# Softmax attention: masks of the maximum added on VectorE, masked exponentials of the first layer zeroed by index on GpSimd

### What is the reference?

```python
# L0: sliding window of 128
rel = jnp.arange(S)[:, None] - jnp.arange(S)[None, :]
mask = jnp.where((rel >= 0) & (rel < 128), 0.0, -1e30)
scores = jnp.einsum('bhqd,bhkd->bhqk', q, k) / sqrt(8) + mask
attn = jax.nn.softmax(scores, axis=-1)
y = jnp.einsum('bhqk,bhkd->bhqd', attn, v)          # then y @ Wo.T
# L2: chunks of 64
blk = idx // 64 * 64; qb = blk[:, None]; kb = blk[None, :]
masked = (qb >= kb) & (idx[None, :] - idx[:, None] - 2 * (kb - qb) >= 1)
scores = jnp.where(masked, -jnp.inf, scores)        # softmax, values, projection as above
```

### What does the change do?

VectorE's reduction of the maximum becomes one instruction that adds a mask from SBUF (f32) to the scores in PSUM and takes the maximum, in both layers; the sum is written back over the scores. TensorE forms no masks for the maximum any more. In the first layer TensorE also forms none for the exponentials: ScalarE takes the exponential of unmasked scores, and GpSimd then sets the elements outside the window to zero in place, by two index selections a slot; the product with the values waits for GpSimd in place of ScalarE. In the third layer the masks of the exponentials stay on TensorE.

```diff
@@ -594,7 +594,7 @@
     if windowed:
-        MASKS, MAX_MASK, EXP_MASK = 6, [(0, 1), (1, 0)], [(4, 0), (3, 1)]
+        MASKS = 6
         max_slots = [[(0, 0, 2, 0, 0, 1, [(0, 0)]), (1, 0, 2, 256, 0, 2, [(1, 256), (0, 384)])],
                      [(2, 1, 2, 0, 1, 2, [(1, 0), (0, 128)]), (3, 2, 2, 256, 2, 2, [(1, 256), (0, 384)])]]
         exp_slots = [[(0, 0, 2, 0, 0, 2, [(0, 0), (1, 128)]), (1, 1, 2, 256, 1, 2, [(0, 256), (1, 384)])],
@@ -611,6 +611,7 @@
     N = SLOTS * GH
     NP = 8
     NSE = 3
+    MASKED = 2 if windowed else 4
     NV = N // GH
@@ -669,6 +670,7 @@
         qm_st = [sb(f"qm_st{i}", [P, CH], F32R) for i in range(2)]
         k_st = [sb(f"k_st{i}", [P, CH], F32R) for i in range(2)]
         k_head = [sb(f"k_head{g}", [P, GH, CH], F32R) for g in range(GROUPS)]
+        max_mask = sb("max_mask", [P, MASKED, P])
         mx = sb("mx", [P, HEADS, NB])
         m_rest = sb("m_rest", [P, NB, GH])
         m_stage = sb("m_stage", [P, NB, P], BF16)
@@ -684,7 +686,7 @@
         BANK = {b: ps(f"bank_{b}", [P, CH]) for b in "AB"}
         A, B = BANK["A"], BANK["B"]
-        masks_loaded, zeroed = sem("masks_loaded"), sem("zeroed")
+        masks_loaded, zeroed, mask_made = sem("masks_loaded"), sem("zeroed"), sem("mask_made")
         full = {b: sem(f"full_{b}") for b in "AB"}
         free = {b: sem(f"free_{b}") for b in "AB"}
         norm = Norm(nc, ctx, net, name, shared=(full["B"], free["B"]), gate=gate)
@@ -693,6 +695,7 @@
         smax_full, smax_read = sem("smax_full"), sem("smax_read")
         m_stepped, m_staged = sem("m_stepped"), sem("m_staged")
         sexp_full, exp_done, pv_done = sem("sexp_full"), sem("exp_done"), sem("pv_done")
+        probs_kept = sem("probs_kept") if windowed else exp_done
         ot_read, rden_ready, attn_hi = sem("ot_read"), sem("rden_ready"), sem("attn_hi")
         bias_ready, v_ready = sem("bias_ready"), sem("v_ready")
@@ -752,8 +755,30 @@
                     for layer, part in WEIGHTS[1:]:
                         pool.dma_start(net.raw[layer][:], net.dram[layer][part]).then_inc(net.raw_loaded[layer], 16)
+                def keep_allowed(c, g, s):
+
+                    pool.wait_ge(exp_done, (c * GROUPS + g) * N + s + 1)
+                    if not isinstance(c, int):
+                        settle(pool, net)
+                    tile = probs[(g * N + s) % NP]
+                    if s < GH:
+                        two = tile[:].rearrange("p (n h k) -> p n h k", h=2, k=P)
+                        own, past = two[:, :, 0, :], two[:, :, 1, :]
+                    else:
+                        own, past = tile[:, P:3 * P].rearrange("p (n k) -> p n k", k=P), tile[:, 3 * P:].unsqueeze(1)
+                    pool.affine_select(own, own, [[0, 2], [1, P]], ALU.is_ge, 0.0, base=0, channel_multiplier=-1)
+                    pool.affine_select(past, past, [[0, past.shape[1]], [-1, P]], ALU.is_gt, 0.0, base=0,
+                                       channel_multiplier=1).then_inc(probs_kept, 1)
+
+                def windowed_body(c, lag, more):
+                    for g in range(GROUPS):
+                        for s in range(N):
+                            keep_allowed(c, g, s)
+                            if g == 2 and s == AT_START + 2 and lag is not None:
+                                norm.pool_root(pool, lag)
+
                 if gate is None:
-                    each(pool, lambda c: norm.pool_root(pool, c))
+                    chunks(pool, lambda: None, windowed_body, lambda: norm.pool_root(pool, NC - 1), first=FIRST)
                 else:
                     gate.pool_begin(pool)
                     norm.pool_root(pool, 0)
@@ -781,13 +806,6 @@
                         mm = pe.transpose(B[:, j * P:(j + 1) * P], src[:, j * P:(j + 1) * P], net.ident[:])
                     mm.then_inc(full["B"], 1)
-                def mask_rows(first, step):
-
-                    if step == 0:
-                        return masks[:, first:first + 2, :].unsqueeze(1).broadcast_to([P, 2, 2, P])
-                    pair = masks[:, first:first + 2, :]
-                    return bass.AP(pair.tensor, pair.offset, [list(pair.ap[0]), [step * P, 2], [1, 2 * P]])
-
                 def max_wait(c, g, s):
                     i = c * GROUPS + g
                     if s == 0:
@@ -812,35 +830,19 @@
                     r, slot = s // SLOTS, max_slots[s % SLOTS]
                     for k, (a, b0, nb, col, u0, nu, mk) in enumerate(slot):
                         mm = pe.matmul(SM[s % 2][:, col:col + nb * P], q_st[g % 2][:, a * P:(a + 1) * P],
-                                       k_head[g][:, r, b0 * P:(b0 + nb) * P], start=not windowed and k == 0,
-                                       stop=windowed and k == len(slot) - 1)
-                    if windowed:
-                        mm.then_inc(smax_full, 1)
+                                       k_head[g][:, r, b0 * P:(b0 + nb) * P], start=k == 0, stop=k == len(slot) - 1)
+                    mm.then_inc(smax_full, 1)
                 def exp_scores(g, s):
                     r, slot = s % GH, exp_slots[s // GH]
                     for k, (a, b0, nb, col, u0, nu, mk) in enumerate(slot):
                         mm = pe.matmul(SE[s % NSE][:, col:col + nb * P], k_head[g][:, r, a * P:(a + 1) * P],
-                                       qm_st[g % 2][:, b0 * P:(b0 + nb) * P], start=not windowed and k == 0,
+                                       qm_st[g % 2][:, b0 * P:(b0 + nb) * P], start=k == 0,
                                        stop=windowed and k == len(slot) - 1)
                     if windowed:
                         mm.then_inc(sexp_full, 1)
-                def max_masks(s):
-                    if windowed:
-                        pe.matmul(SM[s % 2][:], net.ident16[:], mask_rows(*MAX_MASK[s % SLOTS]), start=True, stop=False)
-                        return
-                    last = max_slots[s % SLOTS][-1]
-                    for slot in max_slots[s % SLOTS]:
-                        for k, (table, mcol) in enumerate(slot[6]):
-                            mm = pe.matmul(SM[s % 2][:, mcol:mcol + P], net.ident16[:], masks[:, table, :],
-                                           start=False, stop=slot is last and k == len(slot[6]) - 1)
-                    mm.then_inc(smax_full, 1)
-
                 def exp_masks(s):
-                    if windowed:
-                        pe.matmul(SE[s % NSE][:], net.ident16[:], mask_rows(*EXP_MASK[s // GH]), start=True, stop=False)
-                        return
                     last = exp_slots[s // GH][-1]
                     for slot in exp_slots[s // GH]:
                         for k, (table, mcol) in enumerate(slot[6]):
@@ -850,12 +852,7 @@
                 def max_slot(c, g, s):
                     max_wait(c, g, s)
-                    if windowed:
-                        max_masks(s)
-                        max_scores(g, s)
-                    else:
-                        max_scores(g, s)
-                        max_masks(s)
+                    max_scores(g, s)
                 def slots(c, g, s, c1, g1, ahead_slots):
@@ -863,7 +860,6 @@
                         for m in ahead_slots:
                             max_slot(c1, g1, m)
                         exp_wait(c, g, s)
-                        exp_masks(s)
                         exp_scores(g, s)
                         return
                     for m in ahead_slots:
@@ -881,7 +877,7 @@
                             pe.wait_ge(free["B"], nth("B", "VT", c - 1) + 1)
                         if g == GROUPS - 1:
                             pe.wait_ge(v_ready, c + 1)
-                    pe.wait_ge(exp_done, i * N + (b + 1) * GH)
+                    pe.wait_ge(probs_kept, i * N + (b + 1) * GH)
                     slot = exp_slots[b]
                     for k, (a, b0, nb, col, u0, nu, mk) in enumerate(slot):
                         used = col + (u0 - b0) * P
@@ -1144,10 +1140,15 @@
                     dve.wait_ge(smax_full, i * N + s + 1)
                     if s == 0:
                         wait(dve, m_staged, i)
+                    if not isinstance(i, int):
+                        settle(dve, net)
                     for a, b0, nb, col, u0, nu, mk in slot:
                         used = col + (u0 - b0) * P
-                        last = dve.tensor_reduce(mx[:, GH * g + r, a:a + 1], SM[s % 2][:, used:used + nu * P],
-                                                 AX.X, ALU.max)
+                        first = MASKED - nu if windowed else 0
+                        last = dve.tensor_tensor_reduce(SM[s % 2][:, used:used + nu * P], SM[s % 2][:, used:used + nu * P],
+                                                        max_mask[:, first:first + nu, :].rearrange("p n k -> p (n k)"),
+                                                        1.0, NEG * 2, ALU.add, ALU.max,
+                                                        mx[:, GH * g + r, a:a + 1])
```

(8 more changed lines are left out.)

### What did one profiled run look like?

How to read it: one execution, slowest core, us unless ns; L and a number is a source line. 1 busy time by engine, 2 the same in 40 slices (tenths; PEclk the granted TensorE clock), 3 DMA queues, 4 the chain that set the end, 5 groups by cost and what they waited for, 6 DMA issues and landing times. The chain is left out here.

```text
span 2385.8 us, 38529 instructions
## 1 busy us (share of the span) xinstructions
PE 1930.8 (81%) x11700; PEld 1419.6 (60%) x11700; DVE 1582.6 (66%) x4248; ACT 1263.2 (53%) x2205; POOL 679.7 (28%) x703
## 2 busy tenths in 40 slices
PE   6999999668555999969999999929963877659990
PEld 4777777545333777746666666617842766547770
DVE  5777777479866555557777777726756667546764
ACT  4666566346333445436666666517855222148883
POOL 2000000159413544420011111133651033331663
PEclk7999999779766999979999999969985999869995
DMA  4111010033003455520011110025632000033653
GB/s 140 24 27 29 24 26 25 16 147 151 31 22 90 124 167 174 182 71 19 23 28 31 31 31 27 27 78 190 244 118 88 5 27 26 26 108 108 217 187 109
DMA packets 94094, 191.91 MB, mean 80 GB/s; under 512 B 15372, under 2 KB 54223, under 8 KB 86816
## 3 DMA queue, kind: packets, MB, share of 16 engines
q1 hardware_dynamic: 75712, 142.38, 18.6%
q0 software_dynamic: 18272, 48.21, 6.3%
HBM read 105.04 MB, written 57.72 MB: 68 GB/s over the span
## 5 line engine op out<-in xcount | busy, mean ns | idle before, releaser
L1043 ACT ACTIVATE L_attn_probs<-L_attn_SE 128x384 f32<-128x384 f32 (+1 forms) x640 | 335.6, 535 | 326.6 <-PE L_attn_SE L847 176.6
L1149 DVE TENSOR_REDUCE L_attn_mx<-L_attn_SM 128x1 f32<-128x256 f32 (+3 forms) x1024 | 399.0, 435 | 118.3 <-PE L_attn_SM L836 60.3
L348 POOL TENSOR_TENSOR rstd<-ve,m_half 128x4 f32<-128x4 f32 x48 | 51.9, 1081 | 1068.3 <-DVE ve L342 1068.0
L823 PE MATMUL L_attn_SE<-L_attn_qm_st,L_attn_k_head 128*128 128x256 f32 (+2 forms) x1024 | 322.5, 382 | 4.3 <-DVE L_attn_qm_st L1169 1.9
L814 PE MATMUL L_attn_SM<-L_attn_k_head,L_attn_q_st 128*128 128x256 f32 (+2 forms) x1024 | 311.4, 378 | 10.0 <-DVE L_attn_mx L1149 9.3
L2697 POOL DMA_INDIRECT token_y<-L_ffn_ytok,L_ffn_home x184 | 196.4, 1068 | 191.6 <-DVE L_ffn_ytok L2908 142.5
L814 PEld LDWEIGHTS L_attn_SM<-L_attn_k_head,L_attn_q_st 128*128 128x128 f32 x1024 | 192.0, 195 | 56.3 <-DVE L_attn_mx L1149 29.8
L823 PEld LDWEIGHTS L_attn_SE<-L_attn_qm_st,L_attn_k_head 128*128 128x128 f32 x1024 | 189.2, 195 | 36.4 <-ACT L_attn_probs L1043 20.8
L2956 DVE TENSOR_TENSOR L_ffn_h_lo<-L_ffn_h,L_ffn_h_hi 128x512 fp32r<-128x512 f32 x216 | 150.5, 697 | 68.9 <-ACT L_ffn_h_hi L2792 64.5
L2791 ACT ACTIVATE L_ffn_h<-L_ffn_H,L_ffn_ew 128x512 f32<-128x512 f32 x216 | 149.8, 694 | 85.8 <-PE L_ffn_H L485 78.8
L889 PE MATMUL L_attn_OT<-L_attn_probs,L_attn_vals 128*32 128x256 f32 (+3 forms) x2048 | 150.5, 400 | 1.3 <-ACT L_attn_probs L1043 1.2
(11 more groups left out here) (430 smaller groups left out, 4737.1 us busy)
## 6 DMA issues: line engine op xcount, KB each, us to landing
L_ffn_ew<-split_w SPq DMA_DIRECT2D x47, 1026.5 KB, 5.4
split_w<-es_both POOLq DMA_DIRECT2D x34, 512.0 KB
slot_x<-es_zero SPq DMA_DIRECT2D x8, 2080.0 KB, 10.5
L_attn_k_head<-L_attn_k_st SPq DMA_DIRECT2D x256, 64.0 KB, 2.0
L_ffn_wt<-L_ffn_weight_rows SPq DMA_DIRECT2D x8, 2048.0 KB, 7.1
x_tok<-x_new SPq DMA_DIRECT2D x48, 256.0 KB, 2.3
L_ffn_xs<-slot_x SPq DMA_DIRECT2D x46, 260.0 KB
es_raw<-in_L_ffn_w POOLq DMA_DIRECT2D x34, 256.0 KB, 4.7
```

Source lines behind the costliest of these rows:

```text
L823: mm = pe.matmul(SE[s % NSE][:, col:col + nb * P], k_head[g][:, r, a * P:(a + 1) * P], qm_st[g % 2][:, b0 * P:(b0 + nb) * P], start=not wi ...
L1043: act.activation(probs[(g * N + s) % NP][:, lo:hi], SE[s % NSE][:, lo:hi], ACT.Exp).then_inc(exp_done, 1)
L1149: last = dve.tensor_reduce(mx[:, GH * g + r, a:a + 1], SM[s % 2][:, used:used + nu * P], AX.X, ALU.max)
```

### How long did it take before?

| | us |
|---|---|
| time, median of 3 (2388.86 to 2398.3) | 2392.34 |
| the profiled execution: its own time | 2387.57 |
| its span in the trace | 2385.8 |
| TensorE (PE) busy over the span | 1930.8 (81%) |
| VectorE (DVE) busy | 1582.6 (66%) |
| ScalarE (ACT) busy | 1263.2 (53%) |
| GpSimd (POOL) busy | 679.7 (28%) |

### What was expected?

The prediction took TensorE to bound both attention stages, with VectorE leading in the first layer after the change. 2392 us less 56 (first layer) and 34 (third) gave 2302 us, range 2250 to 2385.

### Did it help?

The kernel needs nearly the same time, 0.37% less.

| | before | after |
|---|---|---|
| time, median of 13 runs each | 2390.6 us | 2383.74 us |
| ratio, after to before | | 0.9963, 95% interval 0.9945 to 0.998 |
| span of the profiled execution | 2385.8 us | 2382.9 us |

A forecast was written before the change was run, and what follows sets the result against it.

The forecast's parts named there:

- 56 from the first layer's attention: First layer's attention: VectorE leads after the change at 1.38 us a slot, saving 0.22 us in each of 256 slots, 56 us.
- That TensorE bounds both stages: Both attention stages: TensorE is the bound, busy 97 to 98% of their time at a granted clock of 1.00.
- What the masks held TensorE for: TensorE, both layers: without the mask matmuls a slot gives back about 0.36 us in the first layer, 0.13 in the third.
- That the busiest engine would then set the slot: First layer: VectorE, at 1.38 us a slot, leads over TensorE's 1.24 us and sets the slot.
- The price of add-and-reduce: VectorE: add-and-reduce costs only 50 ns an instruction and some issue more than a reduction, 1.38 us a first-layer slot.
- The third layer, 34 us faster: Third layer's attention: VectorE needs 1.00 + 0.12 us, near TensorE's 1.18; 0.09 us in each of 384 slots saved.
- GpSimd just under the slot: First layer: GpSimd's two selections, 448 elements a slot, take 0.6 to 1.4 us, just about under the slot.
- the upper price: GpSimd's selections in the first layer at its two-input rate (1505 ns for 512 elements): 1.4 us a slot.

### Why the prediction missed

The forecast was 2302 us, 90 us less: 56 from the first layer's attention and 34 from the third's. The direction was right and 7 us came: 16.1 us in the first layer, and 10.4 us lost in the third. The 2383.7 us measured lie 1.3 us inside the forecast's range (2250 to 2385 us), which says nothing for the mechanism.

The main cause: most of the time that TensorE was relieved of did not shorten the attention, because TensorE then waited for VectorE's maxima (its weight loads 39.6 of 220 us, against 8.6), and moving the masks to VectorE made just that engine slower; in the third layer it also made VectorE's loop body so long that the engine paused for 2.5 us at each branch back. With the masks gone from TensorE and the plain reduction kept on VectorE, the kernel took 0.9784 of the time before (0.9752 to 0.9816), 51 us less; add-and-reduce, its accumulator reads and increments gave all but 7 us of that back (0.9963, 0.9945 to 0.998).

**That TensorE bounds both stages: right.** It was busy 215 of 220 us in the first layer and 280 of 290 in the third, at a granted clock of 1.00.

**What the masks held TensorE for: near, if anything too small.** The forecast took 0.36 us a slot of 1.60 us in the first layer. (The slot was 1.56 us, 397.7 us over 255 steps; counting matmuls in a stretch gave too few, as some records are missing. In the third layer it was 1.28 us, 490.7 over 383, and not 1.31.) Before, weight loads of one maximum's slot, from its mask to the next slot's mask:

```profile
303.49 0.10 PEld L831 LDWEIGHTS L_attn_SM<-L_attn_masks,ident 128*128 128x128 bf16 x1
...
303.49 0.42 PEld L814 LDWEIGHTS L_attn_SM<-L_attn_k_head,L_attn_q_st 128*128 128x128 f32 x2
...
303.95 0.10 PEld L842 LDWEIGHTS L_attn_SE<-L_attn_masks,ident 128*128 128x128 bf16 x1
```

After, the same without a mask:

```profile
303.16 0.30 PEld L832 LDWEIGHTS L_attn_SM<-L_attn_k_head,L_attn_q_st 128*128 128x128 f32 x2 [0.33 <-DVE L_attn_mx L1148]
303.39 0.30 PEld L839 LDWEIGHTS L_attn_SE<-L_attn_qm_st,L_attn_k_head 128*128 128x128 f32 x2
```

A slot's scores begin 0.46 us after the slot ahead with a mask and 0.23 us without, so each mask held the engine for 0.23 us and the two of a slot for 0.46, at most 118 us in 256 slots. Where TensorE has stood idle, less is gained, as the forecast said: the first score's weights are then loaded in view. After, matmuls behind such a wait:

```profile
304.74 0.50 PE L832 MATMUL L_attn_SM<-L_attn_k_head,L_attn_q_st 128*128 128x256 f32 x2
305.08 0.40 PE L839 MATMUL L_attn_SE<-L_attn_qm_st,L_attn_k_head 128*128 128x256 f32 x2
```

Here the step is 0.34 us. Either way this term does not explain the miss: 16.1 us of the stretch came back.

**That the busiest engine would then set the slot: this step failed.** The forecast gave VectorE 1.38 us a slot of the first layer and took that for the slot. After the change VectorE is busy 189 of 220 us and TensorE 185; a slot takes 1.50 us (381.6 us over 255 steps) where VectorE is busy 1.29. Neither is full, since the two work on two score buffers in turn: TensorE fills a buffer, VectorE reads it among its other work, and TensorE may go on only when it is back. With GpSimd zeroing the exponentials and nothing changed for the maximum, VectorE had no more to do than before, TensorE was relieved of up to 59 us, and still only 21.5 us came, while its weight loads waited 28.2 us of 220 for the maxima, against 8.6. With no masks added by VectorE and its reductions cut to 128 columns, the two stretches fell by 20 and 27 us against whole reductions, though VectorE had not been full. How much of this is the two buffers as such is not settled: with three of them, and one fewer for the exponentials, the third layer became 18 us shorter and the first 11 us longer. Nor is the rest of the first layer's idle time (TensorE 192 of 220 us busy even with short reductions) settled. The trace shows VectorE waiting there for ScalarE's projections (24.7 us of 220) ahead of the reductions, but no run changed that.

**The price of add-and-reduce: enough in busy time, but its read was left out.** The forecast added 50 ns an instruction and some issue, to 1.38 us of VectorE a slot, and 1.29 were measured. The arithmetic cost less than the 50 ns (455 against 417 ns for 256 elements, 695 against 685 for 512). But a second instruction follows each, 141 ns to read the accumulator. It overlaps with what comes next on VectorE, yet it writes the maximum (mx), which TensorE's waits name, so the buffer comes back only after it. The Trainium skill, in "Vector Engine (DVE) Microarchitecture Reference", section 3.10, says that the accumulator outlives the instruction and is read by a separate one; the trace agrees, with 1024 reads for 1024 add-and-reduces. In the first layer the plain reduction without the increment is worth 15.7 us (12.8 with the increment kept), and the whole maximum's part is not worth having there: 381.6 us with it, 376.2 without.

**The third layer, 34 us faster: wrong in sign, 10.4 us slower.** With the plain reduction the third layer takes 472.2 us, 18.5 less than before, so about half of the 34 us was there to be had. Against that the change lost 28.9 us in two parts that two runs show alike. 17.1 us go with the branch back of VectorE's loop: they appear when only the semaphore increments are added to the plain reduction (489.3 us), and go from the change when its loop is written out (484.0; the time then is 0.9914 of that before, against 0.9963). In the change this is four pauses of 2.5 us and, behind three of them, a granted clock of 0.51 to 0.55. The other 11.8 us are the add-and-reduce and its read (501.1 against 489.3, and 484.0 against 472.2). No row of the kernel before points to the first part; a loop's length on an engine was not in the forecast at all.

**GpSimd just under the slot: right that it is clear of the path, but the upper price was too dear.** The forecast had 0.6 to 1.4 us a slot (by its two rates, 448 elements come to 0.53 and 1.32 us). Two selections took 0.7 to 0.85 us (412 and 434 ns of 256 elements, 292 of 128), near the copy's rate. Without any selection the layer is 4.6 us shorter. The Trainium skill, "GPSIMD Engine Reference", section 4.1, says that GpSimd is roughly at line rate for one input and about twice slower for two; the trace agrees for one: 412 ns where VectorE's reduction of as many elements takes 415.

**Clock: not the cause in the first layer.** The granted clock fell to 0.97 from 1.00 in both stretches, after gaps such as 1.9 us of waiting for VectorE. Were TensorE the bound throughout, 3% of both stretches would be 26 us (an estimate). But with GpSimd's part alone the clock was 1.00, and still only 21.5 us came. In the third layer the fall is part of the 17.1 us: with the loop written out the clock was 1.00.

### What carries over to other kernels?

An engine that is 98% busy hides how tightly the next one is coupled to it: before work is moved off it, ask who hands it its buffers back, through how many of them, and whether the work goes to that very engine. Here the work should go to the engine that nobody waits for (GpSimd, 21.5 us gained in the first layer) and not to the one that is waited for (VectorE, nothing gained in the time). Ask also whether the work is needed: the maximum is only subtracted, and leaving out its masks altogether was worth 51 us. Masked scores can then only raise it, so this holds as long as they do not raise it so far that the exponentials of the allowed ones vanish; no run here tried such inputs. And count the instructions of a loop body: a few dozen more, even ones that compute nothing, can cost a pause at each branch back.

### What did the runs show of the hardware?

- A longer loop body can cost a pause at each branch back. With add-and-reduce, or with only 48 more semaphore increments in the third layer's chunk, the instruction queue fetched 19 packets between 1240 and 1500 us (1 before, 3 with the plain reduction), and VectorE paused for 2.4 to 2.8 us at the branch. Written out, the same work ran with 10 packets and no pause, and the stretch was 17.1 us shorter. In the first layer, whose loop body grew too, there was no such pause (0.3 us on issue in all) and no packet between 160 and 360 us. How long a body may be was not measured.
- Add-and-reduce with maximum is two instructions on VectorE: 455 ns for 256 elements (a second operand and a write-back for 38 ns more than the reduction), and 141 ns to read the accumulator. The next instruction can start beside the read.
- GpSimd selects by index at 412 ns for 128x256 f32 and 292 ns for 128x128. VectorE's other instructions in the first layer took as long beside it as before (751 and 752 ns for the 512-element scalar-tensor-tensor), so it did not slow them.
